# First scores of the next batch ahead of a softmax sum, the fourth batch's rows added by VectorE, and a counter split in two

**Profiler page.** How to read it: one execution, slowest core, us unless ns; L and a number is a source line. 1 busy time by engine, 2 the same in 40 slices (tenths; PEclk the granted TensorE clock), 3 DMA queues, 4 the chain that set the end, 5 groups by cost and what they waited for, 6 DMA issues and landing times.

```text
span 528.5 us, 7401 instructions
## 1 busy us (share of the span) xinstructions
PE 449.6 (85%) x2258; PEld 364.9 (69%) x2258; DVE 437.4 (83%) x524; ACT 227.4 (43%) x545; POOL 279.6 (53%) x214
## 2 busy tenths in 40 slices
PE   1599987798988999999999979997899782939972
PEld 1488857785656888888888867885788561418852
DVE  5999469969960899869929997699969999998477
ACT  1145556633223645555565635453455340222131
POOL 2330004650440648887888788878887980650000
PEclk9999998999999999999999999998899895969997
DMA  8856616356355629944997399549945996898714
GB/s 302 287 220 190 179 40 227 113 149 170 109 171 195 174 82 256 265 124 127 267 237 204 111 249 264 167 128 260 275 123 143 247 250 258 214 375 325 241 57 143
DMA packets 44843, 104.61 MB, mean 198 GB/s; under 512 B 6849, under 2 KB 23490, under 8 KB 43782
## 3 DMA queue, kind: packets, MB, share of 16 engines
q1 hardware_dynamic: 38086, 86.56, 54.1%
q0 software_dynamic: 6720, 17.58, 12.0%
HBM read 35.95 MB, written 21.76 MB: 109 GB/s over the span
## 4 chain that ended last, share of the span: by engine, by line
PE 55%; DVE 16%; POOL 9%; DMA 7%; issue 7%; ACT 3%; SPq 2%; POOLq 0%; DVEq 0%
PE bank_d L1025 19%; PE bank_d L1034 11%; PE bank_d L1095 5%; POOL acc L597 4%; DMA xs<-normalised,reads 3%; PE bank_d L1023 3%; PE q_ps L1034 3%; POOL xs L567 2%; POOL routed L604 2%; DVE sco L891 2%; PE q_ps L1127 2%; PE bank_d L1030 2%; PE bank_d L1161 2%; DMA w_e<-shared 2%; PE bank_d L1178 2%
## 5 line engine op out<-in xcount | busy, mean ns | idle before, releaser
L1025 PE MATMUL bank_d<-w_e,tile_f 128*128 x560 | 145.3, 382 | 0.0
L597 POOL TENSOR_TENSOR acc<-acc,vslots 128x1024 f32<-128x1024 f32 x42 | 99.9, 2379 | 57.9 <-DVE vslots L951 56.8
L1025 PEld LDWEIGHTS bank_d<-w_e,tile_f 128*128 128x128 f32 x560 | 97.2, 192 | 8.4 <-issue 0.2
L567 POOL DMA_INDIRECT xs<-normalised,reads x70 | 78.9, 1127 | 38.9 <-ACT tile_f L682 16.7
L604 POOL DMA_INDIRECT routed<-ys,writes x70 | 73.9, 1055 | 20.6 <-issue 18.5
L951 DVE TENSOR_TENSOR vslots<-vslots,prb_ps 128x1024 f32<-128x1024 f32 x42 | 50.7, 1212 | 16.1 <-DMA vslots<-v 16.1
L886 DVE TENSOR_TENSOR kslot<-q_ps,kslot 128x1024 f32<-128x1024 f32 x48 | 58.4, 1217 | 2.4 <-DMA kslot<-rows 2.4
L891 DVE TENSOR_REDUCE sco<-kslot 128x64 f32<-128x1024 f32 x48 | 57.5, 1212 | 0.0
L1023 PE MATMUL bank_d<-brow,tile_row 128*128 128x256 f32 x140 | 53.5, 382 | 3.1 <-ACT tile_f L692 1.3
L700 ACT ACTIVATE ys<-bank_d,slot_w 128x256 f32<-128x256 f32 x70 | 33.2, 474 | 36.9 <-PE bank_d L1025 33.4
L583 POOL TENSOR_TENSOR vslots<-vslots,cst 128x560 f32<-128x560 f32 x8 | 14.9, 1866 | 54.1 <-DVE vslots L858 54.1
(11 more groups left out here) (173 smaller groups left out, 881.2 us busy)
## 6 DMA issues: line engine op xcount, KB each, us to landing
kslot<-rows SPq DMA_DIRECT2D x24, 448.0 KB
vslots<-v SPq DMA_DIRECT2D x21, 448.0 KB
rows<-in_x SPq DMA_DIRECT2D x16, 512.0 KB, 9.0
normalised<-rows SPq DMA_DIRECT2D x8, 512.0 KB, 3.2
w_e<-routed SPq DMA_DIRECT2D x4, 1024.0 KB, 9.0
kslot<-rows SPq DMA_DIRECT2D x8, 504.0 KB
kslot<-rows SPq DMA_DIRECT2D x8, 480.0 KB
w_e<-in_w SPq DMA_DIRECT2D x2, 1792.0 KB, 10.5
```

Source lines behind the costliest of these rows:

```text
L567: pool.indirect_dma_start(xs[:, m % XR, :], None, xn_dram, bass.IndirectOffsetOnAxis(ap=reads[:, m:m + 1], axis=0), bounds_check=NT * P - ...
L597: pool.tensor_tensor(dst, dst, src, ALU.add).then_inc(pv_added, 1)
L1025: mm = pe.matmul(o, left(c), right(c), start=False, stop=c == CH - 1)
```

**Timings so far.**

| what | us |
|---|---|
| median of 3 runs | 532.89 (527.52 to 533.85) |
| the profiled execution's own time | 530.26 |
| its span | 528.5 |
| PE busy | 449.6 (85%) |
| DVE (VectorE) busy | 437.4 (83%) |
| POOL (GpSimd) busy | 279.6 (53%) |
| ACT (ScalarE) busy | 227.4 (43%) |

**Task.**

```python
xn = _layernorm(x, axis=-1)
s = _L0_attn_ref(xn, ...)        # attn = where(fenwick_mask, q k^T * scale, -inf); softmax; @ v; @ W_proj + b_proj
g = _silu(_L0_ffn_ref(xn, ...))  # shared expert + sum over the two chosen experts, weighted
x = x + s * g
```

**Change tried.** It does three things. In the plan, the first score product, the second and the first sum of the next batch are placed between the exponent and `sm2`. The fourth batch's expert rows are added by VectorE (`dsum`, then `silu` on ScalarE) in place of TensorE's `gsum`, and the stages at the end are put in another order. The counter `pv_added` becomes two, one for even and one for odd batches, so that a wait counts the additions of its own parity only.

```diff
-OWN = 4
+OWN = 3
...
-    out += product(5) + product(6) + [("gsum", 3, 0), ("gsum", 3, 1)] + product(7) + [("dsum", 4), ("silu", 4)]
-    out += product(8) + [("comb", 3), ("store", 3)] + product(9) + [("dsum", 5), ("silu", 5), ("comb", 4), ("store", 4)]
-    out += [("mixl", 0), ("mixl", 1), ("dsum", 6), ("silu", 6), ("proj", B - 1, 0), ("comb", 5), ("store", 5), ("dsum", 7), ("silu", 7)]
+    out += product(5) + product(6) + [("dsum", 3), ("silu", 3)] + product(7) + [("dsum", 4), ("silu", 4)]
+    out += product(8) + product(9) + [("mixl", 0), ("mixl", 1), ("comb", 3), ("store", 3), ("dsum", 5), ("silu", 5)]
+    out += [("proj", B - 1, 0), ("comb", 4), ("store", 4), ("dsum", 6), ("silu", 6), ("comb", 5), ("store", 5)]
+    out += [("dsum", 7), ("silu", 7)]
...
+def first_scores(b):
+    return [("smul", b, 0), ("smul", b, 1), ("sred", b, 0)]
...
-        s += [("sm1", b)] + pv(b - 1, ND - 2) + pv(b - 1, ND - 1) + [("sm2", b)]
+        s += [("sm1", b)] + pv(b - 1, ND - 2) + pv(b - 1, ND - 1) + (first_scores(b + 1) if b < B - 1 else []) + [("sm2", b)]
+    if b > 1:
+        s = [x for x in s if x not in first_scores(b)]
...
-        pv_done, pv_added = sem("pv_done"), sem("pv_added")
+        pv_done, pv_added = sem("pv_done"), [sem("pv_added0"), sem("pv_added1")]
...
+        def sums(b, n):
+            return pv_added[b % 2], b // 2 * (ND - 1) + n
...
-                        dve.wait_ge(pv_added, (b - 1) * (ND - 1) + 2)
+                        dve.wait_ge(*sums(b - 1, 2))
...
-                            if b * (ND - 1) + i > 1:
-                                dve.wait_ge(pv_added, (b - 1) * (ND - 1) + HALF if i == 1 else b * (ND - 1) + i - 1)
+                            if b or i > 1:
+                                dve.wait_ge(*(sums(b - 1, HALF) if i == 1 else sums(b, i - 1)))
...
-                        dve.wait_ge(pv_added, b * (ND - 1) + i - 1)
+                        if b >= 2 or i > 1:
+                            dve.wait_ge(*sums(b, i - 1))
```

More of the change, by code:

```diff
@@ L199, in attention @@
         return last_products()
-    s = [("smul", b, 0)] if b < B else []
+    s = [("smul", b, 0)]
     for i in range(ND):
@@ L516, in _ @@
                         m = n - VS
-                        sp.wait_ge(pv_added, m // NSH * (ND - 1) + m % NSH + WHOLE)
+                        sp.wait_ge(*sums(m // NSH, m % NSH + WHOLE))
                     shift(vslots[:, n % VS, :], vbuf[b % 2][:], DIST[i], v_in[n % VS])
@@ L532, in _ @@
                     if GS <= b < 2 * GS:
+                        assert b - GS < OWN
                         drained(sp, ("gsum", b - GS, 0), ("gsum", b - GS, 1))
@@ L593, in _ @@
                     pool.wait_ge(pv_done, b * ND + i + 1)
-                    pool.wait_ge(pv_added, b * (ND - 1) + i - 1)
+                    pool.wait_ge(*sums(b, i - 1))
                     src = part[:, 0:TC - DIST[i] // P * C] if i < WHOLE else vslots[:, ring(i, b) % VS, :]
                     dst = flat(acc[b % 2][:])[:, lo // P * C:]
-                    pool.tensor_tensor(dst, dst, src, ALU.add).then_inc(pv_added, 1)
+                    pool.tensor_tensor(dst, dst, src, ALU.add).then_inc(pv_added[b % 2], 1)
                 if kind == "band":
@@ L955, in _ @@
                         dve.wait_ge(pv_done, b * ND + i + 1)
-                        dve.wait_ge(pv_added, b * (ND - 1) + i - 1)
+                        if b >= 2 or i > 1:
+                            dve.wait_ge(*sums(b, i - 1))
                         to = flat(acc[b % 2][:])[:, lo // P * C:]
-                        dve.tensor_tensor(to, to, dst, ALU.add).then_inc(pv_added, 1)
+                        dve.tensor_tensor(to, to, dst, ALU.add).then_inc(pv_added[b % 2], 1)
                 if kind == "last":
@@ L969, in _ @@
                     if i < VS:
-                        dve.wait_ge(pv_added, (B - 2) * (ND - 1) + WHOLE + 1 + i)
+                        dve.wait_ge(*sums(B - 2, WHOLE + 1 + i))
                     else:
@@ L1133, in _ @@
                     dst, fullsem = take(stage)
-                    pe.wait_ge(pv_added, (ND - 1) * (b + 1))
+                    pe.wait_ge(*sums(b, ND - 1))
                     for t in range(TT):
```

**Forecast.** VectorE and GpSimd waiting for each other from 306 to 395 us, then a full VectorE, were taken as the bound. 6 us from the counter and 7 from the tail made 13: 532.9 becomes 520 us, between 511 and 529.

**Outcome.** Faster: a run takes 2.8% less time than it did.

The changed kernel takes 516.05 us (514.79 to 516.41, four runs) against 531.24 us (527.52 to 533.85) for the kernel before beside it: a ratio of 0.9715 with a 95% interval of 0.9647 to 0.9783, or 15.2 us less. The profiled execution has a span of 514.2 us.

What follows compares the result with a forecast made beforehand.

Steps and rivals of the forecast that it cites:

- The tail: At the kernel's end, VectorE's 10.2 us wait for TensorE's fourth-batch sums goes, two additions cost 2.4 us; 7 us taken.
- The counter: From 306 to 395 us, splitting it removes VectorE's 14.2 us wait for GpSimd's sums; 6 us credited, value slots limiting it.
- The moved scores: They fill VectorE's 21.1 us wait for the exponent, but the longest, 14.2 us, lies where TensorE limits; nothing counted.
- Behind 395 us VectorE is full, so what is gained stays gained: After 395 us VectorE is busy 54.2 us in 55, so time gained before is kept; no separate size.
- The way to a slower kernel: Three moved operations, about 3.6 us, delay six batches' probabilities: 22 us less 7 at the end, 548 us; slower: chance 0.05.
- The sum: Over the whole kernel, the gains total 13 us, so 532.9 us becomes 520 us.

**Why the prediction was right, and where its steps were off.**

The main cause of the 15.2 us is the tail, the stretch from VectorE's last softmax sum to its last instruction. Before, TensorE summed the fourth batch's expert rows behind its transposing products, and VectorE stood still 10.2 us until those sums were there. With nothing changed but these sums handed to VectorE, in the old order of stages, the kernel took 521.49 instead of 531.1 us (ratio 0.9822, 0.9785 to 0.9859), and the tail 48.3 instead of 56.4 us. In the whole change the profiled execution's tail is 8.7 us shorter, and what comes before it 5.5 us. The second cause is the split counter: alone it took the kernel from 529.32 to 523.67 us (ratio 0.9890, 0.9853 to 0.9926).

The product of these two ratios is 0.9714, the whole change 0.9715, but that they agree so closely is luck. With the fourth batch's sums handed over and the stages put in the new order, as the change has them, the same tail of 48.3 us came with a ratio of only 0.9898 (524.89 us, 0.9833 to 0.9963), and then the product is 0.979. So the times alone leave open how the 15.2 us divide. The lengths of the tail agree better: 55.6 to 56.7 us in the four profiled kernels in which TensorE makes these sums, 47.7 to 48.3 in the three in which VectorE does.

**The tail, forecast at 7 us: right, a little too low.** The step was 10.2 us of wait less 2.4 us for two additions, with a little taken off for the last projections. They cost nothing that can be seen: the tail became 8.7 us shorter in the changed kernel, and 8.1 us with the sums alone. The new order of the last stages, which the prediction did not price by itself, did not shorten the tail: with it and without it the tail takes 48.3 us.

**The counter, forecast at 6 us of the 14.2 us wait: the size was right, the reason about half of it.** The step said that a VectorE that runs ahead meets GpSimd again at the value slots, the buffers for shifted values that a DMA fills when GpSimd has added what was in them. How much that would take was credited and not worked out, so the match of size (5.7 us measured with the counter split alone) is in part luck. With the counter split alone the stretch from the third to the last softmax sum became 7.0 us shorter, from 249.3 to 242.3 us. The wait of 14.2 us was gone; of what was lost again, 4.0 us went into longer waits for value slots (13.1 to 17.1 us) and 2.6 us into VectorE's instructions themselves (busy 219.3 to 221.9 us), which the prediction had not counted on. The 2.6 us are little more than the spread: with one counter and the scores in their old place, three kernels show 217.2 to 219.3 us.

In the whole change, with the scores moved too, the loss took the other form. Between the same two softmax sums VectorE's idle time fell by 15.7 us, from 30.0 to 14.3, with only 7.9 us left of the wait for value slots, but its busy time grew by 8.0 us, from 219.3 to 227.3. It took both parts to do that: with the scores moved alone the busy time was 219.6 us, with the counter alone 221.9, with both and the old tail 226.6. One place shows it, first in the kernel before, then after the change, VectorE's rows and behind them GpSimd's, each addition by itself (start, length, instruction):

```profile
284.43 3.20 DVE L951 TENSOR_TENSOR part<-v,prb_far 128x768 f32<-128x768 f32 x1
287.66 0.96 DVE L958 TENSOR_TENSOR acc<-acc,part 128x768 f32<-128x768 f32 x1
...
284.44 2.36 POOL L597 TENSOR_TENSOR acc<-acc,vslots 128x1024 f32<-128x1024 f32 x1
```

```profile
277.33 3.91 DVE L964 TENSOR_TENSOR part<-v,prb_far 128x768 f32<-128x768 f32 x1
281.27 2.99 DVE L972 TENSOR_TENSOR acc<-acc,part 128x768 f32<-128x768 f32 x1
```

```profile
278.04 2.37 POOL L610 TENSOR_TENSOR acc<-acc,vslots 128x1024 f32<-128x1024 f32 x1
...
280.55 2.90 POOL L610 TENSOR_TENSOR acc<-acc,vslots 128x1024 f32<-128x1024 f32 x1
```

Two VectorE operations that take 0.95 and 0.97 us on average with GpSimd's additions cut to 16 columns took 3.91 and 2.99 us, beside two GpSimd additions that take up the 5.41 us from 278.04 to 283.45. Before, only the first of the two was stretched, to 3.20 us, and with the counter split alone it took 2.28 us there and the second again 0.96. With GpSimd's additions cut to 16 columns, VectorE's operations of the attention with two inputs in SBUF fell to their short lengths, its busy time fell from 450.8 to 422.6 us, and the products with probabilities in PSUM stayed as they were. The rows read as if VectorE stood still while GpSimd added. Its product before ended 0.83 us after the addition beside it (287.63 against 286.80 us), and its two operations after the change 0.83 and 0.82 us after the two additions (281.24 against 280.41, 284.26 against 283.45), each time a little under the 0.95 and 0.97 us that these operations take with the short additions. So do the other rows: after the change 14 of VectorE's operations between 200 and 464 us took over 1.25 times the shortest of their kind. All have two inputs in SBUF, all lie beside a GpSimd addition, and the time from the end of that addition (the first, where there are two) to their own end is 0.12 to 0.14 us under their shortest length. The mean of the product of exponent and inverse is 1.30 us after the change against 0.70 with the short additions, and that of the product with probabilities in PSUM 1.21 either way. It is not always VectorE that is held up: at 465.39 us such an operation took its short 0.82 us, and the GpSimd addition that began 0.10 us behind it took 2.93 us, where 2.37 is the median. In the place above VectorE's row starts 0.7 us ahead of GpSimd's, and yet it is VectorE's operation that took four times its length. So the starts of the rows do not tell which of the two is held up, and what decides it, no run here shows.

**The moved scores, forecast at nothing: right beside the split counter, not quite alone.** The longest wait, 14.2 us for the exponent of the second batch, became one of 14.5 us for q, which TensorE makes, so the reason given, that TensorE is the limit there, held: TensorE was busy 13.6 us of these 14.5, and 12.6 of the 14.2 before. Alone the move gave about 2 us (ratio 0.9961, 0.9934 to 0.9987); in its profiled execution VectorE's wait for value slots between the third and the last softmax sum fell from 13.1 to 9.1 us and its wait for GpSimd's sums from 14.2 to 11.8. Beside the split counter it gave nothing (523.67 us without, 523.77 with): the wait for value slots fell from 17.1 to 11.1 us, and VectorE's busy time grew from 221.9 to 226.6. That the two cancel was not foreseen, so the forecast of nothing was in part luck.

**"Behind 395 us VectorE is full, so what is gained stays gained": held, with a small loss.** The profile after has VectorE busy 50.1 us of 55 there, with waits of 3.0 us for q and 1.5 us for value slots around the seventh batch's softmax; a VectorE that comes earlier meets a TensorE that is not ready.

**The way to a slower kernel did not open.** The three moved operations were to delay each batch's probabilities by 3.6 us, up to 22 us in all. With the scores moved alone the kernel was not slower but about 2 us faster: VectorE does the same operations in another order, and in the old plan too they stood ahead of the next sums over values.

**The sum.** The forecast of 520 us was 4 us too high. The terms gave 13 us where 15.2 were measured, and the kernel before came out at 531.24 us beside the changed one, 1.7 us under the 532.9 that the forecast started from.

**What to carry to other kernels.**

A wait at the end of the kernel, on an engine that does the remaining work, is worth its whole length less the work put in its place; here 10.2 less 2.4 us gave 8. A wait removed in the middle was worth less here: 14.2 us of it gave 5.7. What eats the gain need not show as another wait: compare the busy time of the same instructions before and after, group by group, and look for means that have grown. And changes of order can trade one form of loss for the other: with the counter split, moving three operations took 6.0 us off the waits for value slots and put 4.7 us on VectorE's own instructions, and the time stayed the same.

**What the runs showed of the hardware.**

VectorE's operations with two SBUF inputs took longer in many places beside GpSimd's additions (the product of values and far probabilities for 768 columns 1.65 us on average after the change, 3.91 at the longest, against 0.95 with the short additions), and the profile counts this as busy time and not as a wait. With the additions cut to 16 columns VectorE was busy 422.6 us, 28.2 us less than after the change. The kernel before had much of this already: an estimate from the busy times, 437.4 plus 2.4 us for the two additions it lacks less 422.6, puts it at 17 us there, some 8 of them in the subtraction ahead of the exponent, which took 1.82 us before, 1.72 after the change and 0.82 with the short additions. The kernel with the short additions is 10.6 us faster than the changed one (505.47 against 516.05 us, each beside its own kernel before); how much of that is the stretching and how much GpSimd's shorter work was not separated.
